# One register load for a tile's row and column on the transfer queue, and two key loads cut in four pieces

## The edit

The table's four blocks become four neighbouring numbers for each tile (row, column, weight offset, count). SP fetches row and column with one register load instead of two, and without the assertions on their bounds that came with each load; GpSimd and TensorE still load their number with one asserted load. The two 1 MB key loads inside layer 0 become four loads of 256 KB each, issued after tiles 54, 56, 58, 60 and 78, 80, 82, 84.

```diff
--- before.py
+++ after.py
@@ -73,6 +73,8 @@
 WALL = E * WEXP
 QUARTER = WEXP // 4
 QUARTERS = 4 * E
+OWN_TABLE = "tables_rest keeps it within these bounds for every tile"
+PIECES = 4
 EARLY_EXPERTS = 5
 BEFORE = 4 * EARLY_EXPERTS, 12
 C_BASE, C_STEP, C_ROW, C_TILE, C_TOKEN = 0, E, 2 * E, 2 * E + NT, 2 * E + NT + 1
@@ -363,7 +365,7 @@
         def keys_loaded(t):
-            return 16 if t < 4 else 16 * (t // 2)
+            return 16 * PIECES if t < 2 else 16 if t < 4 else 16 * (t // 2 + (PIECES - 1) * (1 - t % 2))
         keys_ahead = at("keys_ahead", [P, 2, key_width], L_AT)
@@ -448,9 +450,11 @@
                     sp.wait_ge(xt_done, i - XG + 1)
                 if i >= META:
                     sp.wait_ge(ys_out[i % YS], 16 * ((i - META) // YS + 1))
-                c = i - FIRST[layer]
-                at = sp.value_load(ids[0:1, P + c:P + c + 1], min_val=0, max_val=DUMMY)
-                col = sp.value_load(ids[0:1, 2 * P + c:2 * P + c + 1], min_val=D, max_val=ROW - 2)
+                c = 4 * (i - FIRST[layer])
+                _, (at, col) = nc.values_load_multi_w_load_instructions(
+                    ids[0:1, c:c + 2], engines=(mybir.EngineType.SP,), skip_runtime_bounds_check_because=OWN_TABLE)
+                at = nc.s_assert_within(at, 0, DUMMY, skip_runtime_bounds_check_because=OWN_TABLE)
+                col = nc.s_assert_within(col, D, ROW - 2, skip_runtime_bounds_check_because=OWN_TABLE)
                 sp.dma_start(xg[:, i % XG, :], region_d[layer][bass.ds(at, P), 0:D]).then_inc(xg_in[i % XG], 16)
                 sp.dma_start(meta[:, i % META, :], region_d[layer][bass.ds(at, P), bass.ds(col, 2)]) \
                     .then_inc(xg_in[i % XG], 16)
@@ -463,6 +467,10 @@
                 if t > 3:
                     sp.wait_ge(s_done, 2 * t - 7 if t < 6 else t - 1)
                 sp.dma_start(keys_at(t), keys_d[t]).then_inc(keys_in[key_slot(t)], 16)
+
+            def load_keys_piece(t, n):
+                cols = slice(key_width // PIECES * n, key_width // PIECES * (n + 1))
+                sp.dma_start(keys_at(t)[:, cols], keys_d[t, :, cols]).then_inc(keys_in[key_slot(t)], 16)
             send_pads(0)
             for j in range(1, NBLK):
@@ -473,12 +481,12 @@
             sp.wait_ge(ids_ready, 1)
             for i in range(FIRST[0], FIRST[1]):
                 load_rows(0, i)
-                if i == 54:
+                if i in (54, 56, 58, 60):
                     sp.wait_ge(ey_done, 48)
-                    load_keys(0)
-                if i == 78:
+                    load_keys_piece(0, (i - 54) // 2)
+                if i in (78, 80, 82, 84):
                     sp.wait_ge(ey_done, 72)
-                    load_keys(1)
+                    load_keys_piece(1, (i - 78) // 2)
             def load_values(b):
                 n = B // NBLK
@@ -620,7 +628,7 @@
                 c = i - FIRST[layer]
                 landed = None
                 if c >= 2 and i >= 2 + YS:
-                    landed = pool.value_load(ids[0:1, 3 * P + c:3 * P + c + 1], min_val=16,
+                    landed = pool.value_load(ids[0:1, 4 * c + 3:4 * c + 4], min_val=16,
                                              max_val=16 * ((i - 2) // YS + 1))
                 pool.wait_ge(ey_evac, i + 1)
                 pool.wait_ge(xg_in[i % XG], 32 * (i // XG + 1))
@@ -1152,18 +1160,19 @@
                 dve.tensor_tensor(lines[:, 3:4], lines[:, 3:4], places[:, C_LANDED + layer:C_LANDED + layer + 1], ALU.add)
                 chain(dve.tensor_scalar(expert_at, expert_at, E - 1.0, None, ALU.min))
                 chain(dve.tensor_scalar(row_at, row_at, float(P), -float(DUMMY), ALU.mult, ALU.add))
-                dve.tensor_scalar(lines[:, 0:1], expert_at, float(WEXP), None, ALU.mult)
-                chain(dve.tensor_scalar(lines[:, 2:3], expert_at, 2.0, float(D), ALU.mult, ALU.add))
+                dve.tensor_scalar(lines[:, 2:3], expert_at, float(WEXP), None, ALU.mult)
+                chain(dve.tensor_scalar(lines[:, 1:2], expert_at, 2.0, float(D), ALU.mult, ALU.add))
                 chain(dve.tensor_scalar(lines_odd, valid_at, -1.0, places[:, C_ODD:C_ODD + 1], ALU.add, ALU.mult))
-                dve.tensor_tensor(lines[:, 2:3], lines[:, 2:3], lines_odd, ALU.add)
+                dve.tensor_tensor(lines[:, 1:2], lines[:, 1:2], lines_odd, ALU.add)
                 chain(dve.scalar_tensor_tensor(out=row_at, in0=expert_at, scalar=float(REGION), in1=row_at,
                                                op0=ALU.mult, op1=ALU.add))
                 chain(dve.tensor_tensor(row_at, row_at, valid_at, ALU.mult))
-                dve.tensor_scalar(lines[:, 1:2], row_at, float(DUMMY), None, ALU.add).then_inc(lines_ready, 1)
+                dve.tensor_scalar(lines[:, 0:1], row_at, float(DUMMY), None, ALU.add).then_inc(lines_ready, 1)
             def copy_ids(layer):
                 dve.wait_ge(lines_done, layer + 1)
-                dve.tensor_copy(ids[0:1, 0:4 * P], bank[5][0:1, 0:4 * P]).then_inc(ids_ready, 1)
+                dve.tensor_copy(ids[0:1, 0:4 * P].rearrange("p (t c) -> p c t", c=4),
+                                bank[5][0:1, 0:4 * P].rearrange("p (c t) -> p c t", c=4)).then_inc(ids_ready, 1)
             def add_sum(n):
                 through = STEPS + SHARED_SLABS * n
@@ -1634,7 +1643,7 @@
                         if i - first < E:
                             pe.wait_ge(e_split, QUARTERS * layer + 4 * (i - first + 1))
                         c = i - first
-                        at[i] = pe.value_load(ids[0:1, c:c + 1], min_val=0, max_val=(E - 1) * WEXP)
+                        at[i] = pe.value_load(ids[0:1, 4 * c + 2:4 * c + 3], min_val=0, max_val=(E - 1) * WEXP)
                         for k in range(DK):
                             part = slice(P * k, P * (k + 1))
                             cols = bass.ds(at[i] + 2 * HID * k, 2 * HID)
```

## The program it belongs to

```python
def mixture(x, gate_w, up, down):               # both layers, in essence
    cw = combine_weights(softmax(x @ gate_w.T))  # [2048, 16], 6 or 4 entries of a row nonzero
    for e in range(16):
        g, u = split(x @ up[e].T)
        y = y + cw[:, e:e + 1] * ((silu(g) * u) @ down[e].T)
    return y

x = x + retention(layernorm(x), ctx)
x = x + mixture(layernorm(x), ...)    # layer 0, top 6
x = x + attention(layernorm(x), ctx)  # 16 heads, keys and values from ctx
x = x + mixture(layernorm(x), ...)    # layer 1, top 4, plus a shared expert
```

## Baseline

| what | value |
|---|---|
| time, median of three runs (lowest, highest) | 911.26 us (911.19, 913.84) |
| the profiled execution: its own time, its span in the trace | 913.04 us, 911.2 us |
| TensorE / GpSimd / DVE / ScalarE busy | 83% / 57% / 57% / 48% of the span |
| first and last transpose of layer 0's tiles, in the trace | 237.3 us, 444.3 us |
| first and last transpose of layer 1's tiles | 702.1 us, 875.1 us |
| SP's waits for TensorE at L452, 250 to 446 us | 6 of them, 1.8 us in total |
| SP's waits for TensorE at L452, 700 to 890 us | 6 of them, 4.6 us in total |

### Its profile

The page is one execution under the profiler, slowest core; times in us unless marked ns, Lnnn a source line. Parts: engine busy times, 40 slices in busy tenths (PEclk is TensorE's granted clock), DMA queues, the critical chain, the costliest instruction groups (busy, mean ns, idle before and its releaser), DMA issues. The chain is left out here.

```text
span 911.2 us, 20652 instructions
## 1 busy us (share of the span) xinstructions
PE 757.1 (83%) x5066; PEld 636.1 (70%) x5085; DVE 517.9 (57%) x1373; ACT 441.6 (48%) x1058; POOL 521.0 (57%) x495
## 2 busy tenths in 40 slices
PE   5987789999689989899949887679787899999970
PEld 2665668878578889798815454467676799988860
DVE  5374756898475534354436767536547754544434
ACT  3145365555475645465533544234137765555540
POOL 2096547777166666566633553667752567666660
PEclk9997879999799999999977998959799999999995
DMA  9900047987267667777777743229643677766758
GB/s 298 314 26 24 24 138 272 311 309 275 83 101 114 103 107 117 137 120 142 111 229 274 276 139 100 93 101 407 261 151 71 94 111 119 112 109 109 118 70 282
DMA packets 117598, 144.73 MB, mean 159 GB/s; under 512 B 34768, under 2 KB 101968, under 8 KB 114896
## 3 DMA queue, kind: packets, MB, share of 16 engines
q1 hardware_dynamic: 87056, 101.58, 35.7%
q0 software_dynamic: 30432, 41.83, 26.2%
HBM read 93.16 MB, written 57.31 MB: 165 GB/s over the span
## 5 line engine op out<-in xcount | busy, mean ns | idle before, releaser
L633 POOL DMA_INDIRECT sums<-ys,meta x87 | 135.0, 1552 | 96.2 <-ACT ys L849 53.8
L633 POOL DMA_INDIRECT last<-ys,meta x79 | 123.3, 1561 | 88.6 <-ACT ys L849 72.9
L609 POOL DMA_INDIRECT region<-row_buf,place_idx x136 | 139.8, 1028 | 41.0 <-issue 40.7
L1375 PE MATMUL psum<-experts_hi,xTe_hi 128*128 x332 | 124.3, 375 | 19.1 <-issue 12.9
L1236 DVE TENSOR_TENSOR xTe_lo<-psum,xTe_hi 128x256 fp32r<-128x256 f32 x166 | 70.3, 424 | 113.0 <-ACT xTe_hi L829 112.8
L1376 PE MATMUL psum<-arena,xTe_hi 128*128 x332 | 108.7, 327 | 0.0
L1377 PE MATMUL psum<-experts_hi,xTe_lo 128*128 x332 | 108.7, 327 | 0.0
L1375 PE MATMUL psum<-experts_hi,hTe_hi 88*128 x332 | 108.3, 326 | 0.2
L849 ACT ACTIVATE ys<-psum,meta 128x256 f32<-128x256 f32 x166 | 78.7, 474 | 57.2 <-PE psum L1377 55.2
L834 ACT ACTIVATE work<-psum 128x176 f32<-128x176 f32 x166 | 52.7, 318 | 95.1 <-PE psum L1377 93.2
L1247 DVE TENSOR_TENSOR work<-work,psum 128x176 f32<-128x176 f32 x166 | 55.8, 336 | 72.9 <-ACT work L834 72.7
(11 more groups left out here) (273 smaller groups left out, 1823.1 us busy)
## 6 DMA issues: line engine op xcount, KB each, us to landing
xg<-region SPq DMA_DIRECT2D x166, 128.0 KB
arena<-in_wexp SPq DMA_DIRECT2D x32, 608.0 KB, 5.7
arena<-in_keys SPq DMA_DIRECT2D x14, 1024.0 KB, 5.2
w_raw<-in_w SPq DMA_DIRECT2D x25, 384.0 KB, 5.9
region<-xn SPq DMA_DIRECT2D x32, 144.0 KB
arena<-in_vals SPq DMA_DIRECT2D x4, 1088.0 KB, 8.7
arena<-last SPq DMA_DIRECT2D x8, 512.0 KB, 7.5
meta<-region SPq DMA_DIRECT2D x166, 1.0 KB
```

The lines of the kernel that those rows point to most:

```text
L609: pool.indirect_dma_start(region_d[layer], bass.IndirectOffsetOnAxis(ap=place_idx[:, t, k:k + 1], axis=0), row_buf[:, t, :], None).then_in ...
L633: pool.indirect_dma_start(by_parity[layer], bass.IndirectOffsetOnAxis(ap=meta[:, i % META, 0:1].bitcast(U32), axis=0), ys[:, i % YS, :], N ...
L1375: pe.matmul(out, a[0], b[0], start=start, stop=False)
```

## Measured

The edit saved 3.1% of the run time.

The changed kernel takes 883.88 us (879.93 to 886.28) against 911.23 us: ratio 0.9689, 95% interval 0.9648 to 0.9729. Ratios and intervals here go by fast runs alone, so a ratio is not quite the quotient of the two medians.

What follows compares the result with a forecast made beforehand. TensorE was taken to set the pace in both expert stages, SP's transfer queue right behind. Savings of 8.1, 2.5, 2 and about 1 us, 13 to 14 us, less 4 us, gave about 10 us: 901.5 us, range 894 to 908.5 us.

Steps and rivals of the forecast that it cites:

- SP never runs ahead: Both expert stages before the change: SP waited for TensorE only 6 times among the 87 tiles of layer 0.
- every hiccup is passed on and not caught up: Expert stages: delays in SP's queue, such as the 1 MB key load, reach TensorE; one such wait was 2.70 us.
- The gap halves: SP's 1.34 us after the meta issue, testing semaphores, loading and asserting two registers, was estimated to halve.
- SP needs about 1.5 us a tile: Expert stages: SP, from 2.19 us, runs up to four tiles ahead, then waits for TensorE almost every time.
- TensorE's waits for rows, 8.1 and 2.5 us: TensorE's waits for rows, 8.1 us in layer 0 and 2.5 us in layer 1, nearly all to go.
- a third of the issue gaps in layer 0: Perhaps a third of TensorE's 6.5 us of issue gaps, which should follow stalls for rows, to go: 2 us.
- 1 us at the start: About 1 us to be gained at the expert stage's start.
- a gain of 13 to 14 us: Sum of the forecast savings in row waits, issue gaps and stage start, before 4 us were taken off.
- Minus 4 us: Taken off the gain, since GpSimd's scatters, whose landings end both expert stages, follow TensorE only partly.
- The key pieces: Layer 0's key loads: same bytes, but a row load stands behind a quarter of them; no term in the sum.
- The way to the other side: Earlier rows share DMA engines with scatters, lengthening GpSimd's chain 0.1 us a tile: near 916 us; slower by over 0.3%: 0.05.

## Looking back

### Why the prediction was wrong

The mechanism was named, and its size was wrong by a factor of nearly three: 10 us forecast, 27 us measured.

**What caused the gain.** SyncE's queue (SP) needed 2.17 us at the least for a tile's two transfers, and TensorE needs 2.13 us for the tile's products, so SP could never catch up after a delay. With its delays its mean interval in layer 0 was 2.47 us, and TensorE's from tile to tile 2.48 us. Without the assertions and with the loads joined it needs 1.52 us, and the loads of a tile's rows go out 7.5 us ahead of their use instead of 4.3 us. With the register load alone the kernel took 888.5 us (ratio 0.976); with the key pieces alone, 913.4 us (ratio 1.000); and with the whole change, but register loads long enough to bring SP back to 2.24 us, 927.6 us (ratio 1.013). SP's pace is the cause.

**"SP never runs ahead", and every hiccup is passed on and not caught up.** Right. By the view of the queue's waits SP waited for TensorE at 17 of 166 tiles before and at 132 after; it stood idle for over 0.1 us ahead of a tile's register load at 10 before and at 131 after.

**The gap halves, SP needs about 1.5 us a tile.** Right: 0.67 us after 1.34 us, and 1.52 us. The assertions were the larger part. With both assertions put back behind the joined load the interval was 2.08 us and half of the gain was gone; with two plain loads instead of the joined one it was 1.63 us and the gain stayed.

**TensorE's waits for rows, 8.1 and 2.5 us, a third of the issue gaps in layer 0, and 1 us at the start: a gain of 13 to 14 us.** This is the step that failed. The waits shown for rows are a fraction of what late rows cost. The stages themselves gave the size: at 2.13 us a tile, layer 0's 86 intervals are 183.2 us and layer 1's 78 are 166.1 us, but the stages took 213.5 and 187.7 us, so 30.3 and 21.6 us lay above TensorE's pace. After the change 7.3 and 9.0 us do. The change brought back 35.4 us there, and other stretches gave back about 7 us. Of the 1 us at the start about 0.5 us came: TensorE's wait ahead of layer 0's second transpose fell from 1.37 to 0.82 us.

Why the waits understate the loss can be seen in two tiles of the kernel before (timeline, TensorE: the transpose, and the first product that follows):

```profile
270.47 0.38 PE L1625 MATMUL psum<-ident,xg 128*128 128x128 f32 x2
270.62 0.42 PE L1375 MATMUL psum<-experts_hi,xTe_hi 128*128 x1
...
272.69 0.44 PE L1625 MATMUL psum<-ident,xg 128*128 128x128 f32 x2
273.54 0.43 PE L1375 MATMUL psum<-experts_hi,xTe_hi 128*128 x1 [0.41 <-issue]
...
275.52 0.39 PE L1625 MATMUL psum<-ident,xg 128*128 128x128 f32 x2
```

No wait for rows is shown at either. By the semaphore updates in the trace the rows of the first had landed at 269.73 us, and those of the second at 272.65 us, 0.04 us ahead of the transpose. Yet after the transpose at 270.47 us the product follows within 0.15 us, and after the one at 272.69 us it takes 0.85 us; that tile lasts 2.83 us. Between the two, TensorE's queue reads the expert's offset into a register, with an assertion. The view of that line, first for 270 to 271.5 us, then for 272 to 274 us:

```profile
L1637 PEldq TENSOR_LOAD <-work x1: 301/301/301, 269.9 to 269.9; - x1
...
L1637 PEldq TENSOR_LOAD <-work x1: 300/300/300, 272.8 to 272.8; - x1
L1637 PEldq FUSED_REGOPS  x1: 151/151/151, 273.2 to 273.2; - x1
```

When the rows are there, the queue is ahead of the array and this load runs before the transpose does. When they come late, the queue stands at the wait for them, and the load follows it in the open, put down as "issue". So rows can be late for the queue without being late for the array.

Taken tile by tile, this places nearly all of what layer 0 got back. Before the change, 13 of its transposes behind the first started within 0.1 us of the landing of their rows, and at each of the 13 the register load came after the transpose's start. The 24 intervals on either side of these transposes took 23.4 us more than 24 times 2.13 us, while the waits for rows shown ahead of the transposes come to 9.7 us. After the change one transpose is that close, and its two intervals lose 0.3 us. The difference is the 23 us by which layer 0 came closer to TensorE's pace. In layer 1 there were 8 such transposes, with 11.3 us around them, and none after.

I had counted 2 us of 6.5 us of these gaps in layer 0, and none in layer 1; they fell from 6.5 to 0.6 us in layer 0 and from 5.4 to 1.0 us in layer 1. Matmul time fell too, by 8.8 us in layer 0. A part of this is TensorE's clock. Before the change the granted clock fell twice from 1.00 to 0.50, that is from 2.4 to 1.2 GHz, right after TensorE had stood still for 1.62 and for 2.70 us (columns: stretch, length, busy time of PE, PEld, DVE, ACT and POOL with the number of instructions, granted clock, DMA share, GB/s):

```profile
332.70:336.10 3.40, 3.11 (x12) 2.66 (x11) 0.68 (x2) 0.87 (x3) 0.68 (x1) 0.50 0.60 86
377.10:380.50 3.40, 3.10 (x11) 2.60 (x12) 0.42 (x1) 0.67 (x2) 0.00 (x0) 0.50 0.74 116
```

The two tiles concerned took 4.09 us each, so the clock cost at most 3.9 us of the 23.4 us above. After the change it stood at 1.00 from 246 to 430 us. It is not what decides: with register loads long enough to bring SP back to 2.24 us it also stood at 1.00, from 245 to 457 us, and layer 0's tiles took 218.2 us all the same. The rest of the matmul time is not resolved further. And the part of TensorE's register load is read from the traces; no run took that load away.

**Minus 4 us, as the scatters of GpSimd follow only partly.** Too much for the scatters, by the trace. After layer 1's last transpose the end came 35.2 us later, against 36.2 us before, so the scatters followed in full there. Between the stages 6.2 us were given back: the sums are fetched 16.5 us after layer 0's last transpose instead of 14.1 us, and attention took 226.3 instead of 222.6 us. So 2.4 us at one stage's end and -1.0 us at the other's, 1.4 us together, stand against the 4 us. The stretch between the stages lay between 236.6 and 242.8 us in all the kernels that were run, in no order that follows SP's pace, so this part is not put down to the change.

**The key pieces.** Of little weight, as in the prediction, whose sum had no term for them: no change alone (ratio 1.000), and about 4 us of layer 0's stage by the trace when SP runs ahead, which the times are too close to confirm.

**The way to the other side**, scatters that lengthen each other: GpSimd's waits for scatters went from 15.1 us in layer 0 and 12.6 us in layer 1 to 11.1 and 13.9 us. The time did not go up.

The Trainium skill ("Perfetto Trace Analysis", "What DMA-bound means") calls a kernel bound by the DMA sequencer where the issuing engine's track is "solid DMA slices". By that mark SP would not be the bound here. Its transfers filled 0.66 us of a 2.19 us interval, less than a third, and before the change its sequencer set the pace all the same, with register loads and assertions; the measurement decides.

### What to carry to other kernels

When a queue that feeds an engine hardly ever waits for it, the stage can be as long as the queue's own work, as it was here: price a faster queue by the stage's length against tiles times the engine's undisturbed pace (30 us in layer 0, of which 23 us came back), and not by the sum of the waits that the profile shows (8 us). A queue needs to be clearly faster than what it feeds, so that it can catch up after its delays: 1.84 us against 2.13 us was as good as 1.52 us, and 2.08 us lost half of the gain. In a queue that issues two transfers a tile, assertions on registers can cost more than the loads that they guard (0.56 us against 0.47 us here); count the sequencer's instructions between the issues.

### What was not expected of the hardware

A register load's time grows with the numbers that it brings: 267 to 273 ns for one, 467 ns for two, 872 ns for four, so about 200 ns for each further one. Two assertions cost 0.56 us of SP's interval, while their four instructions are 335 ns; the rest passes between instructions. The Trainium skill ("Perfetto Trace Analysis", "Sequencer-only Instruction (DRAIN, etc)") says that the profile shows only the execution of such an instruction, and neither its fetch and decode nor its semaphore push. The rows agree so far: before the change the six instructions of row and column sum to 874 ns and the two that follow them for the address to 71 ns, and from the first one's start to the row load's issue 1.3 us pass (233.5 to 234.8 us).

The issue of the 1 KB meta transfer, 0.33 us as a rule, took up to 1.94 us in the kernel before, and over 0.5 us at 19 of 166 tiles. Such delays are part of what SP has to catch up.
